# Down products moved ahead of the transposes of h in a pipelined mixture-of-experts kernel

### Which function is being tuned?

```python
x = x + _L0_attn_ref(_layernorm(x), W1, b1, W2, b2, W3, b3, A)
x = x + _L0_ffn_ref(_layernorm(x), router, gating, up, down)

# _L0_attn_ref, N = 16
delta = softplus(x @ W1.T + b1)
Bm = x @ W2.T + b2
Cm = x @ W3.T + b3
y = einsum('bln,bldn->bld', Cm, x[..., None] * einsum('bld,bln->bldn', delta, Bm))

# _L0_ffn_ref, 8 experts, D = 256, F = 512
probs = softmax(x @ router)
weights, indices = top_k(probs, 2)
norm_weights = softmax(weights)
h_e = silu(x @ gating[e]) * (x @ up[e])
out = sum over the two chosen e of norm_weights[e] * (h_e @ down[e])
```

### What was edited?

In a turn, TensorE makes the down products of tile t - 2 first and transposes h of tile t - 1 behind them. ScalarE's two steps that follow them change places in the same way: it scales and copies out y of tile t - 2 first, and then copies the high part of the transposed h of tile t - 1.

```diff
@@ ScalarE, slot
                     if t == 1:
                         eng.wait_ge(x2_done, FROM)
-                    if 1 <= t <= TILES:
-                        high_h(t - 1)
                     if 2 <= t:
                         if t == 2 or (t - 2) % TURNS == 0:
                             eng.wait_ge(tabled, table_slot(t - 2))
                         scale_y(t - 2)
+                    if 1 <= t <= TILES:
+                        high_h(t - 1)
                     if t + 2 < TILES:
                         high_x(t + 2)
@@ TensorE, turn
                     if t + 1 < TILES:
                         experts[t + 1] = expert_of(t + 1)
+                    if t >= 2:
+                        down(t - 2, experts[t - 2])
                     if 1 <= t <= TILES:
                         transpose_h(t - 1)
-                    if t >= 2:
-                        down(t - 2, experts[t - 2])
                     if t + 2 < TILES:
                         transpose_x(t + 2)
```

### What did one profiled run look like?

The page is one execution under the profiler, slowest core; times in us unless marked ns, Lnnn a source line. Parts: engine busy times, 40 slices in busy tenths (PEclk is TensorE's granted clock), DMA queues, the critical chain, the costliest instruction groups (busy, mean ns, idle before and its releaser), DMA issues.

```text
span 894.4 us, 20628 instructions
## 1 busy us (share of the span) xinstructions
PE 824.6 (92%) x5122; PEld 726.7 (81%) x5122; DVE 542.0 (61%) x2115; ACT 528.8 (59%) x1078; POOL 416.7 (47%) x497
## 2 busy tenths in 40 slices
PE   6375899999999999999999999999999999999993
PEld 5364788888888888888888888888888888788882
DVE  4899666666666666666666666666666555343330
ACT  6585566666666666666666666666666554343341
POOL 4667244544454344444544554454444445433332
PEclk9786799999999999999999999999999999999997
DMA  8853367677767777667777766776676677777763
GB/s 324 333 219 117 132 179 170 179 187 172 183 171 168 178 186 178 185 169 175 182 190 172 185 181 170 184 176 166 179 182 172 167 178 169 208 163 169 175 146 67
DMA packets 78082, 160.71 MB, mean 180 GB/s; under 512 B 10259, under 2 KB 45077, under 8 KB 76821
## 3 DMA queue, kind: packets, MB, share of 16 engines
q1 hardware_dynamic: 52388, 124.33, 45.8%
q0 software_dynamic: 25584, 35.08, 22.2%
HBM read 111.46 MB, written 49.00 MB: 179 GB/s over the span
## 4 chain that ended last, share of the span: by engine, by line
PE 67%; ACT 11%; DVE 7%; DMA 6%; issue 5%; POOL 1%; ACTq 1%; SPq 1%; POOLq 0%; DVEq 0%
PE gate L1302 6%; PE ybank L1326 6%; PE ybank L1325 6%; PE gate L1304 6%; PE ybank L1321 6%; PE gate L1303 6%; PE up L1302 6%; PE up L1304 6%; PE up L1303 5%; PE hx L1311 5%; DMA out<-yt,idw 5%; PE z L1232 3%; PE hx L1287 2%; PE routing L1263 2%; ACT L774 2%
## 5 line engine op out<-in xcount | busy, mean ns | idle before, releaser
L532 POOL DMA_INDIRECT out<-yt,idw x135 | 213.1, 1578 | 393.7 <-ACT yt L720 225.7
L1046 DVE TENSOR_TENSOR h<-h,up 128x512 f32<-128x512 f32 x135 | 92.9, 688 | 199.0 <-ACT h L707 197.0
L707 ACT ACTIVATE h<-gate 128x512 f32<-128x512 f32 x135 | 80.8, 599 | 190.1 <-PE hx L1311 187.6
L547 POOL DMA_INDIRECT sorted_rows<-rows,pos x120 | 118.4, 987 | 41.2 <-issue 40.9
L1326 PE MATMUL ybank<-dhi,ht 128*128 128x256 f32 x540 | 134.7, 282 | 0.0
L1325 PE MATMUL ybank<-dhi,ht 128*128 128x256 f32 x540 | 134.3, 282 | 0.0
L712 ACT ACTIVATE ht<-hx 128x512 fp32r<-128x512 f32 x135 | 80.6, 597 | 90.5 <-PE ybank L1326 90.5
L1302 PE MATMUL gate<-gate_up_hi,xg_t 128*128 x270 | 122.1, 452 | 11.9 <-ACT h L707 10.3
L1050 DVE TENSOR_TENSOR ht<-hx,ht 128x512 fp32r<-128x512 f32 x135 | 92.9, 688 | 38.5 <-ACT ht L712 36.6
L1304 PE MATMUL gate<-gate_up_hi,xg_t 128*128 x270 | 107.1, 397 | 0.0
L1303 PE MATMUL gate<-gate_up_lo,xg_t 128*128 x270 | 106.6, 395 | 0.0
(11 more groups left out here) (184 smaller groups left out, 1627.7 us busy)
## 6 DMA issues: line engine op xcount, KB each, us to landing
dhi<-down_high SPq DMA_DIRECT2D x135, 512.0 KB, 4.1
xg<-sorted_rows SPq DMA_DIRECT2D x135, 132.5 KB, 2.5
gate_up_raw<-gate_up_in SPq DMA_DIRECT2D x8, 1024.0 KB, 10.5
x<-x_in SPq DMA_DIRECT2D x27, 256.0 KB, 3.9
out<-x SPq DMA_DIRECT2D x27, 256.0 KB, 4.9
down_raw<-down_in SPq DMA_DIRECT2D x8, 512.0 KB, 9.0
down_high<-dhi SPq DMA_DIRECT2D x8, 512.0 KB, 3.4
out<-yt,idw POOLq DMA_INDIRECT x135, 4.0
```

What stands on the lines that cost most here:

```text
L532: eng.indirect_dma_start(out, bass.IndirectOffsetOnAxis(idw[:, k % 8, 0:1].bitcast(u32), 0), yt[:, k % 2], None, compute_op=ALU.add).then_ ...
L547: eng.indirect_dma_start(sorted_rows, bass.IndirectOffsetOnAxis(pos[:, p % 2, k, c:c + 1], 0), rows_of(p)[:, c, :], None).then_inc(scatter ...
L707: A.activation(h[:], gate, ACT.Silu).then_inc(act_done, 1)
L1046: V.tensor_tensor(h[:], h[:], up, ALU.mult).then_inc(h_done, 1)
```

### How long did it take before?

| | |
|---|---|
| time, median of 3 runs | 894.62 us (893.45 to 895.59) |
| profiled execution, own time | 896.14 us |
| its span | 894.4 us |
| TensorE (PE) busy | 824.6 us, 92% |
| VectorE (DVE) busy | 542.0 us, 61% |
| ScalarE (ACT) busy | 528.8 us, 59% |
| GpSimd (POOL) busy | 416.7 us, 47% |
| PE busy in 400 to 600 us | 197.72 us of 200 |
| PE busy in 800 to 860 us | 60.00 us of 60 |
| chain that ended last | PE 67%, ACT 11%, DVE 7%, DMA 6%, issue 5% |
| mean granted clock of TensorE | 0.968 of full speed |
| PE waits of gate L1302 for SiLU L707 | 10.3 us in 19 waits |

### Did it help?

Run time went up by 5.5%.

The kernel after the change takes 943.0 us (942.42 to 943.35), the kernel before 894.53 us beside it; the ratio is 1.0546, 95% interval 1.0529 to 1.0563. It is slower. The profiled span went from 894.4 to 941.2 us, by 46.8 us (the medians differ by 48.5 us, as the profiled execution of the kernel before took 896.14 us, above its median); the number of instructions (20,628) and the mean granted clock of TensorE (0.968) are the same.

The account below looks back on a forecast made before the run. The prediction took TensorE as the bound in the kernel's second half; added waits of 23, 14 and 16 us, together 53 us, less 4 us for overlap, gave 943 us, 8 times in 10 between 920 and 962 us.

Parts of the forecast that it names:

- The chain of 1.19 us: On TensorE, from the end of h's transposes through SiLU to a gate product that flows again: 1.19 us before cover.
- 23 us in the late turns: About 24 late turns without stage work each wait 0.97 us more for SiLU: 23 us added.
- 14 us in the turns with four extra transposes: 26 turns where four transposes of 0.44 us also cover SiLU each wait 0.53 us more: 14 us added.
- The turns with 1.28 and 2.20 us of stage work: Turns whose stage work on TensorE is long enough to hide the wait for SiLU: no loss claimed.
- 16 us in the turns behind the table loads, by ScalarE's order: ScalarE's SiLU and y scaling before h's copy delay table loads and next SiLU about 0.6 us, 26 times: 16 us.
- the third term: In turns behind the two table loads, ScalarE's new order costs 26 times 0.6 us: 16 us added.
- the 4 us taken off for overlap with waits that were there already: Deduction of 4 us from the 53 us sum, for new waits that overlap with existing ones.

### Why was the prediction right, and where one step of it was wrong?

**The main cause.** The change costs 48 us (894.53 to 943.0 us) because there is one buffer of h. SiLU of a tile writes h, so it waits for the transposes that read the h before it, and the next gate products wait for SiLU. The change moved those transposes from a place where 1.43 us of down products stood between them and the gate products to right in front of the gate products, so that SiLU lies bare between the two. With the same new order and two buffers of h (a part of the first stage was left out to make room) the kernel took 882.2 us, as much as with ScalarE's half of the change alone, 882.71 us: with a second buffer TensorE's new order costs nothing. TensorE's half alone, with one buffer, took 942.98 us, as long as the whole change.

**The chain of 1.19 us.** The prediction counted, from the end of the transposes to a gate product that flows, 0.09 us to SiLU, 0.60 us of SiLU, 0.24 us of issue and 0.26 us for a slow first product, and took off what TensorE has to do meanwhile. Right: a late turn, where only 0.22 us of transposes of x cover it, went from 4.84 to 5.82 us, by 0.98 us (0.97 forecast). With the transposes put ahead of the last four down products, 0.48 us more of cover, it took 5.34 us (5.33 from the same count), and the kernel 906.0 us. No other cost of the order is needed for these turns.

**23 us in the late turns (24 of them, 0.97 us each).** Right: from turn 103 on, 24 turns grew by 24.0 us together. The other seven, part of which had waits already, gave 1.6 us back, so that all took 22.4 us more.

**14 us in the turns with four extra transposes.** Right: 5.29 to 5.84 us, 25 times, is 13.6 us. The turns with 1.28 and 2.20 us of stage work hide SiLU as forecast; they grew by less than 0.04 us each.

**16 us in the turns behind the table loads, by ScalarE's order.** This step failed. The term was 8.5 us (5.63 to 5.98 us, 25 times), and its reason was wrong. The prediction said that SiLU and the scaling of y ahead of the copy of h put the table loads and the next SiLU 0.6 us later. With ScalarE in its old order and TensorE in the new one, these turns took 5.96 us all the same, and the kernel 942.98 us. ScalarE's new order does put the table loads later, by 0.28 us in the mean and not by 0.6 (the first starts 7.02 us after the gate products of the turn before with the whole change, and 6.74 us with TensorE's half alone), but this doesn't set the time of SiLU: with the whole change SiLU starts 0.08 us behind the end of the second load, with TensorE's half alone 0.34 us, because it waits for the transposes of h. So with the change these turns are bound by the bare SiLU like the others: without any wait such a turn takes 5.17 us (so it does when ScalarE's half alone is made), with the bare SiLU 5.98 us, 0.81 us more. But before the change they waited for SiLU already, 5.63 less 5.17, 0.46 us of it, which left 0.35 us to lose.

**What the prediction did not see.** ScalarE's half alone makes the kernel faster, 882.71 us, a ratio of 0.9871. In the old order ScalarE reads the tile's expert number into a register behind the copy of h, which itself stands behind a wait for the down products, and this puts idle ScalarE on the way to the table loads: 0.72 us in the turn looked at, 0.40 us in the mean of 25. In the new order the load is done while ScalarE waits. With only that load moved ahead of the copy, and the order of all else as before, the kernel took 882.43 us. Inside the whole change this gain is worth nothing. The bare SiLU sets the length of these turns, and the load is hidden there in either order of ScalarE: with TensorE's half alone the copy of h follows SiLU without a wait, and the scaling follows the copy without a gap in all 25 turns. The change is thus a loss of about 60 us by TensorE's half (882.71 to 943.0 us) that swallows a possible gain of about 11 us.

**The sum.** 22.4 + 13.6 + 8.5 us, 1.4 us in the turns with long stage work and 1.0 us at the end are 46.9 us of span; the prediction had 53 less 4 us. The over-estimate of the third term, 16 less 8.5 or 7.5 us, was met by the 4 us taken off for overlap with waits that were there already (in part what made the third term smaller) and by 2.4 us of small growth that it did not count. That 943 us met the median to the microsecond is luck: the terms were less exact than their sum.

**What the pages say to it.** The Trainium skill, page "Perfetto Trace Analysis", section "Optimization Strategy", holds that a gap that repeats on the engine that should be saturated can mean that there isn't enough SBUF or PSUM for the next tile. This trace agrees: the same 0.72 us gap stands before the first gate product of turn after turn (863.54 and 869.36 us), and a second buffer of 2 KB per partition removed it. The Trainium skill's page "ScalarE: Activation LUTs", section "What ACT_TABLE_LOAD costs", gives about 1283 ns for a load of a function table; the trace has 1.28 us for each of the two in a group. With a drain of about 1380 ns that page of the Trainium skill puts the whole switch at about 2.66 us. This trace differs, and the measurement decides: in the kernel before, the first load begins 0.02 us behind the copy in front of it, and the next instruction 0.01 us behind the load (413.60, 1.28 and 414.89 us).

### What carries over to other kernels?

When two pieces of work on the bounding engine change places, list for each which other engine waits for its end, and how long the chain from there back to this engine is; the cost is that chain less what still stands between. A single buffer that is written by one engine and read by another is such a chain even where no wait on it shows in the profile, because it shows only once it is no longer covered.
Where a register load stands on the path, try it ahead of the wait of the instruction in front of it, and not between that instruction and its own user. And test the halves of a change alone: here one half lost 60 us in company and the other gained 11 us by itself.

### What did the runs show of the hardware?

A load of one number from SBUF into a register of ScalarE takes 0.28 us in the middle of 135, and with the register operations behind it it kept ScalarE idle for 0.72 us on the chain to the table loads in one turn and for 0.40 us in the mean of the 25 turns that have them; once started ahead of a wait of 0.8 us it cost nothing. In the turn shown, its own record lasts 0.86 us, until 0.27 us after the end of the copy that runs beside it, while in others it is over in 0.28 us beside the same copy. Over the 25 turns with table loads it lasts 0.28 to 1.01 us; why it differs so was not tried and stays open.

The first matmul of a run takes 0.49 us in the chain when TensorE has waited for another engine, and 0.23 us when long work stood directly ahead of it (0.34 us behind the short ranking products). So a wait costs TensorE about 0.26 us more than the idle time that the profile shows: 0.72 us idle and 0.26 us make the 0.98 us by which the late turn grew.
